# q, k and v products from a transposed copy of x, with two norms applied behind their products

## The edit

x comes in a second time, transposed by the host, and the q, k and v products read it directly; the tile xn, its transposes and the copy xnT go. The weights of these products, and of the ternary product, are centred in the setup: the mean over their input features is taken off by a product with ones, so that a product over the unnormalized input equals one over the input less its mean. The rows' inverse deviation is applied behind the product: as the scale of the relu and of the v copy on ScalarE, in the elu on VectorE, and in the addition that makes xm. The elu needs exp less 1 as one operand now, made by a further pass `em` on ScalarE. The numbers of `TIMES` are all new; the diff shows a few.

```diff
--- before.py
+++ after.py
@@ -109,47 +109,49 @@
 TIMES = {
     "pe": {
-        "A": {"t1": 2.809, "qk": 2.974, "v": 3.42, "t2": 14.078, "w1": 15.515, "w2": 17.471, "t3": 20.029,
-              "ffn": 21.004, "t4": 23.171},
+        "A": {"qk": 2.9775, "v": 3.4736, "t2": 14.7456, "w1": 15.646, "w2": 17.8716, "t3": 20.0477, "ffn": 21.1723,
+              "t4": 23.3414},
 ...
-        "M": {"z": (0.236, 1.388), "h": (0.831, 1.449), "turn": (3.355, 3.371), "back": (4.832, 4.835)},
+        "M": {"z": (0.0338, 1.4552), "h": (0.8253, 1.5428), "turn": (3.3718, 3.4266), "back": (4.8255, 4.8771)},
 ...
     "sp": {
-        "S": {"load": (-47.934, -31.777), "store": (41.702, 60.326)},
+        "S": {"load": (-46.7465, -33.167), "store": (48.1809, 69.8505), "load_t": (-38.9051, -24.3072)},
 ...
 
 
         xa = sb("xa", NJ, D)
-        xn = sb("xn", 2, D)
+        xT = sb("xT", C, T)
         a_st = sb("a_st", NT, 6)
         a_mv = sb("a_mv", NT, 2)
-        a_rs = sb("a_rs", 2, NT)
-        xnT = sb("xnT", C, P)
+        a_rs = sb("a_rs", PAIR, 2, NT)
         em = sb("em", 2 * D)
         qk = sb("qk", 2 * D)
         ve = sb("ve", D)
 ...
-        in_bank = {"t1": "a0", "qk": "a0", "v": "a1", "t2": "a1", "w1": "a1", "w2": "a0", "t3": "a0", "ffn": "a1", "t4": "a1"}
+        in_bank = {"qk": "a0", "v": "a1", "t2": "a1", "w1": "a1", "w2": "a0", "t3": "a0", "ffn": "a1", "t4": "a1"}
 ...
+            def move_in_t(s, q):
+                sp.dma_start(xT[:, :, :], dram(xt_v, s, q)).then_inc(ld_t[q].sem, 16)
 ...
+            def load_t(s, q):
+
+                if isinstance(s.t, int) and s.t + s.lag == 0 and q == 0:
+                    return
+                sp.wait_ge(A["pv"].sem, A["pv"].at(s, NT * q - 1))
+                sp.wait_ge(A["qk"].sem, A["qk"].at(s, NT * q - 1))
+                move_in_t(s, q)
 ...
             move_in(Pair(0, 0), 0)
+            move_in_t(Pair(0, 0), 0)
             sp.dma_start(cols[:, :], cols_d).then_inc(ld_a, 16)
             sp.dma_start(wqkv[:, :, :], wqkv_d).then_inc(ld_a, 16)
 ...
@@ -427,8 +440,12 @@
                 j = NT * q
                 pool.wait_ge(A["mv1"].sem, A["mv1"].at(s, j + NT - 1))
 
-                pool.wait_ge(A["xn"].sem, A["xn"].at(s, j - 1))
-                affine_tiles(a_rs, a_mv, LN1_ADD, A["neg1"], A["rs1a"], A["rs1b"], A["rs1"], s, q)
+                pool.wait_ge(A["elu"].sem, A["elu"].at(s + -1, j + NT - 1))
+                pool.wait_ge(A["v"].sem, A["v"].at(s + -1, j + NT - 1))
+                inv_sqrt(a_rs[:, q, 0], a_mv[:, :, 1], NT, LN1_ADD, A["rs1a"], A["rs1b"], s, q)
+                pool.wait_ge(A["rs1b"].sem, A["rs1b"].at(s, q))
+                nc.gpsimd.tensor_tensor(a_rs[:, q, 1], a_rs[:, q, 0], consts[:, MINUS, 0:NT], ALU.mult)\
+                    .then_inc(A["rs1"].sem, 1)
 
 ...
             def a_x2(s, j):
                 pool.wait_ge(A["mv2"].sem, A["mv2"].at(s, j))
-                pool.wait_ge(A["n2"].sem, A["n2"].at(s, j - 1))
-                affine_one(b_rs[:, 0], b_mv[:, 0], LN_ADD, A["neg2"], A["rs2a"], A["rs2b"], A["rs2"], s, j)
+                pool.wait_ge(A["x3"].sem, A["x3"].at(s, j - 1))
+                inv_sqrt(b_rs[:, 0, 0:1], b_mv[:, 0, 1:2], 1, LN_ADD, A["rs2a"], A["rs2"], s, j)
 ...
-            def a_xn(s, j):
-                i = j % NT
-
-                act.wait_ge(A["rs1"].sem, A["rs1"].at(s, j // NT))
-                act.wait_ge(A["t1"].sem, A["t1"].at(s, j - 2))
-                nc.scalar.activation(xn[:, j % 2], xa[:, j], ACT.Identity, scale=a_rs[:, 0, i:i + 1],
-                                     bias=a_rs[:, 1, i:i + 1]).then_inc(A["xn"].sem, 1)
-
-            def a_t1(s, j):
-                act.wait_ge(A["t1"].sem, A["t1"].at(s, j))
-                act.wait_ge(A["pv"].sem, A["pv"].at(s, j - 1))
-                act.wait_ge(A["qk"].sem, A["qk"].at(s, j - 1))
-                nc.scalar.activation(xnT[:, :, :], product["t1"].rearrange("p (c t) -> p c t", c=C), ACT.Copy)\
-                    .then_inc(A["e1"].sem, 1)
-
             def a_relu(s, j):
 
+                q, i = divmod(j, NT)
+                act.wait_ge(A["rs1"].sem, A["rs1"].at(s, q))
+                act.wait_ge(A["elu"].sem, A["elu"].at(s, j - 1))
                 act.wait_ge(A["qk"].sem, A["qk"].at(s, j))
-                nc.scalar.activation(em[:, :], a0[:, :], ACT.Relu, scale=-1.0).then_inc(A["relu"].sem, 1)
+                nc.scalar.activation(em[:, :], a0[:, :], ACT.Relu, scale=a_rs[:, q, 1, i:i + 1]).then_inc(A["relu"].sem, 1)
 
             def a_v(s, j):
 
                 act.wait_ge(A["pv"].sem, A["pv"].at(s, j))
                 act.wait_ge(A["kvp"].sem, A["kvp"].at(s, j - 1))
                 act.wait_ge(A["kvg"].sem, A["kvg"].at(s, 4 * j - 1))
-                nc.scalar.activation(ve[:, :], product["v"], ACT.Copy).then_inc(A["v"].sem, 1)
+                q, i = divmod(j, NT)
+                act.wait_ge(A["rs1"].sem, A["rs1"].at(s, q))
+                nc.scalar.activation(ve[:, :], product["v"], ACT.Copy, scale=a_rs[:, q, 0, i:i + 1]).then_inc(A["v"].sem, 1)
 
             def a_exp(s, j):
                 act.wait_ge(A["relu"].sem, A["relu"].at(s, j))
                 nc.scalar.activation(em[:, :], em[:, :], ACT.Exp, scale=-1.0).then_inc(A["exp"].sem, 1)
+
+            def a_em(s, j):
+                act.wait_ge(A["exp"].sem, A["exp"].at(s, j))
+                nc.scalar.activation(em[:, :], em[:, :], ACT.Copy, bias=-1.0).then_inc(A["em"].sem, 1)
 
 ...
-            def a_n2(s, j):
-                act.wait_ge(A["rs2"].sem, A["rs2"].at(s, j))
-                act.wait_ge(A["t3"].sem, A["t3"].at(s, j - 1))
-                nc.scalar.activation(n2[:, :], x2[:, j % 2], ACT.Identity, scale=b_rs[:, 0, 0:1],
-                                     bias=b_rs[:, 0, 1:2]).then_inc(A["n2"].sem, 1)
 
 ...
                     last = nc.vector.tensor_scalar(part, part, g1c[:, c:c + 1], factor * (1.0 + RMS_EPS) ** -0.5,
                                                    ALU.mult, ALU.mult)
                 step(last)
+
+            dve.wait_ge(prep_pe, 1)
+            for c in range(C):
+                nc.vector.scalar_tensor_tensor(wqkv[:, c, 0:2 * D], a0[:, :], -1.0 / D, wqkv[:, c, 0:2 * D],
+                                               ALU.mult, ALU.add)
+                last = nc.vector.scalar_tensor_tensor(wqkv[:, c, 2 * D:], pf[0][:, 0:D], -1.0 / D, wqkv[:, c, 2 * D:],
+                                                      ALU.mult, ALU.add)
+            step(last)
 
             dve.wait_ge(prep_pe, 1)
 ...
             step(nc.vector.tensor_scalar(above, w_flat, tern[:, 2:3], tern[:, 1:2], ALU.is_gt, ALU.mult))
             step(nc.vector.tensor_scalar(w_flat, w_flat, tern[:, 3:4], tern[:, 1:2], ALU.is_lt, ALU.mult))
             step(nc.vector.tensor_tensor(w_flat, above, w_flat, ALU.subtract))
+
+            dve.wait_ge(prep_pe, 2)
+            for c in range(C):
+                last = nc.vector.scalar_tensor_tensor(w12f[:, 2, c], pf[1][:, 0:D], -1.0 / D, w12f[:, 2, c],
+                                                      ALU.mult, ALU.add)
+            step(last)
             step(nc.vector.memset(tern[:, 0:1], 0.0))
             assert done[0] == N_PREP, done
 
 ...
 
             def a_elu(s, j):
 
-                dve.wait_ge(A["exp"].sem, A["exp"].at(s, j))
+                q, i = divmod(j, NT)
+                dve.wait_ge(A["em"].sem, A["em"].at(s, j))
 
                 dve.wait_ge(A["wp"].sem, A["wp"].at(s, 2 * j - 1))
                 dve.wait_ge(A["kvg"].sem, A["kvg"].at(s, 4 * j - 1))
-                nc.vector.scalar_tensor_tensor(qk[:, :], em[:, :], 1.0, a0[:, :], ALU.subtract, ALU.max)\
+                nc.vector.scalar_tensor_tensor(qk[:, :], a0[:, :], a_rs[:, q, 0, i:i + 1], em[:, :], ALU.mult, ALU.max)\
                     .then_inc(A["elu"].sem, 1)
 
             half = prod[:, :].rearrange("p (a b c) -> p a b c", a=HD // 2, b=HD)
 ...
                 dve.wait_ge(A["w2"].sem, A["w2"].at(s, j))
                 dve.wait_ge(A["xa"].sem, A["xa"].at(s, j))
                 dve.wait_ge(A["x3"].sem, A["x3"].at(s, j - 2))
-                dve.wait_ge(A["n2"].sem, A["n2"].at(s, j - 2))
+                dve.wait_ge(A["t3"].sem, A["t3"].at(s, j - 2))
                 nc.vector.tensor_tensor(x2[:, j % 2], xa[:, j], product["w2"], ALU.add).then_inc(A["x2"].sem, 1)
 
 ...
                 dve.wait_ge(A["ffn"].sem, A["ffn"].at(s, j))
 
                 dve.wait_ge(M["keep"].sem, M["keep"].at(s + -1, j))
-                nc.vector.tensor_tensor(xm[:, j], x2[:, j % 2], product["ffn"], ALU.add).then_inc(A["x3"].sem, 1)
+                dve.wait_ge(A["rs2"].sem, A["rs2"].at(s, j))
+                nc.vector.scalar_tensor_tensor(xm[:, j], product["ffn"], b_rs[:, 0, 0:1], x2[:, j % 2], ALU.mult, ALU.add)\
+                    .then_inc(A["x3"].sem, 1)
 
             def a_bn3(s, j):
 ...
         def _(pe):
             credits(pe, nc.tensor)
 
-            pe.wait_ge(prep, 3)
```

(80 more changed lines are left out.)

## The computation

```python
def _layernorm(x, axis=-1, eps=1e-05):
    m = jnp.mean(x, axis=axis, keepdims=True)
    v = jnp.var(x, axis=axis, keepdims=True)
    return (x - m) / jnp.sqrt(v + eps)

def _L0_attn_ref(x, Wq, Wk, Wv, lambda_params, g1, g2, g3, W1, W2):
    xn = _rms(x, g1)                       # 16 heads of 16 lanes
    Q, K, V = xn @ Wq.T, xn @ Wk.T, xn @ Wv.T
    pQ, pK = jax.nn.elu(Q), jax.nn.elu(K)
    Q1, Q2 = jnp.split(pQ, 2, axis=-1)
    K1, K2 = jnp.split(pK, 2, axis=-1)
    kv1 = jnp.einsum('bshe,bshd->bsed', K1, V) * SCALE     # kv2 from K2
    w1 = jnp.einsum('bshe,bsed->bshd', Q1, kv1)            # w2 from Q2, kv2
    attn = (1.0 - LAMBDA_INIT) * _rms(w1 - lmb * w2, g2)
    attn = _rms(attn.reshape(b, s_len, E), g3) + attn
    return gelu(attn @ W1.T) @ W2.T + attn

# x is (32, 512, 256)
x = x + _L0_attn_ref(_layernorm(x), ...)
x = x + _L0_ffn_ref(_layernorm(x), L0_ffn_weight)   # x @ ternary(weight).T * scale
x = x + _L1_attn_ref(_layernorm(x), ...)            # 4 layers of gated linear scans, both directions
x = x + _L1_ffn_ref(_layernorm(x), ...)             # 256 -> 1024 -> 256 with gelu
```

## Where the time went without the edit

| what | value |
|---|---|
| device time, median of 3 (lowest, highest) | 4616.35 us (4614.01, 4616.62) |
| the profiled execution's own time | 4615.0 us |
| span of the profiled execution | 4613.2 us |
| TensorE (PE) matmul busy | 4392.0 us, 95% |
| VectorE (DVE) busy | 4182.9 us, 91% |
| ScalarE (ACT) busy | 3073.5 us, 67% |
| GpSimd (POOL) busy | 2903.4 us, 63% |
| the 256 transposes of xn | 53.0 us as recorded, mean 291 ns (median 273 ns) |
| ScalarE writing xn, copying xnT, writing n2 (128 each) | 75.3, 50.8, 77.0 us |
| mean granted TensorE clock | 0.976 |

### One profiled run, no edit

The page is one execution under the profiler, slowest core; times in us unless marked ns, Lnnn a source line. Parts: engine busy times, 40 slices in busy tenths (PEclk is TensorE's granted clock), DMA queues, the critical chain, the costliest instruction groups (busy, mean ns, idle before and its releaser), DMA issues.

```text
span 4613.2 us, 67610 instructions
## 1 busy us (share of the span) xinstructions
PE 4392.0 (95%) x18178; PEld 2802.2 (61%) x18178; DVE 4182.9 (91%) x6809; ACT 3073.5 (67%) x5691; POOL 2903.4 (63%) x3620
## 2 busy tenths in 40 slices
PE   3678999999999999999999999999999999999998
PEld 1345656666666666666666666666666666666665
DVE  7999999999999999999999999999999999998442
ACT  2456777676777666767767676776767777766553
POOL 4666676676767667576765767766676766666110
PEclk7679999999999999999999999999999999999999
DMA  2000000000000000000000000000000000000000
GB/s 86 5 5 5 6 10 10 5 11 10 6 10 10 11 5 11 10 6 10 10 11 6 11 10 6 10 10 6 10 6 15 6 10 10 6 10 1 10 5 10
DMA packets 35685, 47.63 MB, mean 10 GB/s; under 512 B 1440, under 2 KB 34336, under 8 KB 34848
## 3 DMA queue, kind: packets, MB, share of 16 engines
q1 hardware_dynamic: 34368, 39.09, 2.6%
q10 hardware_dynamic: 864, 3.35, 0.2%
HBM read 25.66 MB, written 16.78 MB: 9 GB/s over the span
## 4 chain that ended last, share of the span: by engine, by line
PE 62%; DVE 24%; issue 11%; POOL 2%; ACT 1%; DVEq 0%; DMA 0%; ACTq 0%; POOLq 0%
PE pz L1036 12%; PE ph L1036 12%; PE pf L968 9%; PE a L968 7%; PE tu L1055 6%; PE pf L1092 6%; DVE prod L784 5%; DVE gh L877 3%; PE tu L1066 3%; PE tu L968 3%; DVE prod L756 3%; DVE wv L792 2%; DVE m_st L884 2%; DVE kv L768 2%; PE a L999 2%
## 5 line engine op out<-in xcount | busy, mean ns | idle before, releaser
L443 POOL TENSOR_TENSOR prod_g<-ve,qk 128x512 f32<-128x512 f32 x512 | 750.0, 1483 | 71.0 <-DVE qk L743 67.9
L1036 PE MATMUL pz<-hs,wgru 128*128 128x512 f32 x1536 | 728.5, 597 | 0.0
L1036 PE MATMUL ph<-hs,wgru 128*128 128x512 f32 x1536 | 723.0, 593 | 0.0
L877 DVE TENSOR_TENSOR_SCAN gh<-ga,gh 128x512 f32<-128x512 f32 x512 | 657.9, 1304 | 4.7
L612 ACT ACTIVATE ga<-pz,bz_half 128x512 f32<-128x512 f32 x512 | 353.1, 690 | 432.2 <-PE pz L1036 431.8
L634 ACT ACTIVATE mn<-tu,m_rs 128x256 f32<-128x256 f32 x1024 | 495.7, 563 | 209.7 <-POOL m_rs L416 207.9
L641 ACT ACTIVATE hs<-tu,cols 128x512 f32<-128x512 f32 x512 | 375.4, 784 | 348.2 <-PE tu L1066 347.8
L792 DVE TENSOR_REDUCE wv<-prod 128x128 f32<-128x2048 f32 x256 | 583.6, 2280 | 3.9
L784 DVE TENSOR_TENSOR prod<-qk,kv 128x2048 f32<-128x2048 f32 x256 | 583.6, 2280 | 0.4
L408 POOL TENSOR_TENSOR r<-r,neg_half 128x16 f32<-128x16 f32 (+1 forms) x256 | 542.3, 2118 | 20.0
L412 POOL TENSOR_TENSOR m_rs<-m_mv,consts 128x4 f32<-128x4 f32 x256 | 55.3, 216 | 756.0 <-DVE m_mv L892 750.4
(11 more groups left out here) (118 smaller groups left out, 9060.1 us busy)
## 6 DMA issues: line engine op xcount, KB each, us to landing
xa<-in_x SPq DMA_DIRECT2D x32, 512.0 KB, 3.9
out_x<-xf SPq DMA_DIRECT2D x32, 512.0 KB, 2.9
wgru<-in_wgru SPq DMA_DIRECT2D x1, 4096.0 KB, 23.9
ff<-in_ff ACTq DMA_DIRECT2D x2, 1024.0 KB, 11.8
wqkv<-in_wqkv SPq DMA_DIRECT2D x1, 768.0 KB, 7.8
w12f<-in_w12f ACTq DMA_DIRECT2D x1, 768.0 KB, 8.3
wfuse<-in_wfuse SPq DMA_DIRECT2D x1, 512.0 KB, 24.5
rows<-in_rows ACTq DMA_DIRECT2D x1, 392.0 KB, 3.3
```

The lines of the kernel that those rows point to most:

```text
L443: nc.gpsimd.tensor_tensor(first_d[:, d], v_dh[:, d].unsqueeze(2).broadcast_to([P, 2, HD, H]), k_eh.unsqueeze(1).broadcast_to([P, 2, HD, H] ...
L877: nc.vector.tensor_tensor_scan(h_t, a_t, h_t, 0.0, ALU.mult, ALU.subtract)\
L1036: last = nc.tensor.matmul(zh[z][:, :], wgru[:, v, z, i, c * P:(c + 1) * P], src[:, i], start=i == 0, stop=i == C - 1)
```

## On the chip

New time over old: 0.9932, so faster.

The kernel after took 4584.12 us (median of 4 runs, 4579.11 to 4586.19), the kernel before, on the same chip, 4615.86 us (4614.01 to 4616.62). The ratio is 0.9932, with a 95% interval of 0.9918 to 0.9945: 31.7 us less. The profiled execution took 4586.19 us, the longest of the four, so that the two traces differ by 28.9 us.

A forecast was written before the change was run, and what follows sets the result against it. From 700 us on TensorE was taken to bind, early the attention chain. From 4616 us: 25 off for transposes, 3 for waits, 7 for the head, 5 added for setup, giving 4586 us, 8 in 10 between 4562 and 4608.

The forecast's parts named there:

- TensorE's throughput counts in the steady part: From 700 us on: TensorE binds, 1488.0 busy us of 1500; before 300 us the attention chain's length counts instead.
- a pair of transposes is 0.22 us of it: Pipelined stretch: each removed pair of xn transposes takes 0.22 us; one transpose's 273 ns is latency, not to be summed.
- As a term of the sum, 25 us: Steady part: about 112 tiles (14 of 16 pairs) at 0.22 us of removed transposes each, 25 us gained.
- Waits: I count 3 us gained: TensorE at the attention banks: only the 12.4 us elu wait is notable; the new order gains 3 us.
- 7 us gained by the shorter chain: First tiles: transpose, copy and xn leave the chain, em joins; 1.2 us over some 6 tiles, 7 us gained.
- 5 us lost in the setup: Setup: column-sum product, centring and 512 KB of load cost 5 us.
- The 4.73 us before the first transpose: Head: this interval was to take up part of the 5 us lost in the setup.
- VectorE's new forms have the operands of the old ones, so it stays as it was: VectorE: new forms keep the operands' number and size, so it stays just under TensorE.
- The strongest way to the other side: Steady part: TensorE waits 0.5 us for each of 112 tiles, 56 us, giving 4642 us; slower had chance 0.09.
- the longer hold of bank a0: Attention bank: em holds a0 about 0.6 us longer, which could make TensorE wait in the new order.
- VectorE's small margin: VectorE, with a margin of only 4%, could make TensorE wait in the new order.

## Review

### Why the prediction came out right, and which of its steps did not

The main cause first. The kernel got 31.7 us faster (4615.9 to 4584.1 us) because TensorE, which is busy over 99% of the steady part, has 1.75 us less to do for each pair of sequences, and because a new order of the instructions lets it keep most of this. In the old order VectorE works without a stop for 119.8 of 271 us in each period, and what TensorE saves there it waits. The new order with the old code took 4608.8 us, the new code in the old order 4611.0 us, both together 4584.1 us. With the new code and order and the transposes put back unread, it took 4596.5 us. The period of a pair of sequences went from 271.50 us to 270.60 (order), 269.51 (norms and copy away, transposes kept) and 268.33 us (transposes away).

- **TensorE's throughput counts in the steady part, and a pair of transposes is 0.22 us of it, not the recorded 0.27 us each.** Right as a measure of work: the pipelined work of a period fell by 1.77 us for 8 tiles. As a term of the sum, 25 us, it was mis-sized: putting the transposes back cost 12.4 us in the time and 1.18 us a period, about 17 us over the 14 periods that the term counted, since part of their time falls where TensorE waits for ScalarE otherwise. And it is not to be had without the new order: in the old one the whole new code took 0.68 us off a period.
- **Waits: I count 3 us gained.** This step was much too small. TensorE's waiting and late starts fell from 4.31 to 2.90 us a period, 1.41 us, or 17 us over twelve periods. It counted the wait for the elu and left out the one for the scan, 11.3 us in the same view, and small ones ahead of the transposes of xn, 0.64 us a period. The order did it together with the code: TensorE waited for VectorE's scan and elu 23.7 us between 700 and 4300 us before, 36.1 us with the new code in the old order, and 0.5 us after. In exchange it waits 17.9 us for ScalarE's mn after, 0.7 before.
- **Head: 7 us gained by the shorter chain, 5 us lost in the setup.** The loss failed, not the gain. The first elu came 10.9 us later (39.0 against 28.1 us). The weights, now loaded behind 512 KB of transposed x, were there 5.35 us later; in seven kernels with this load it was 2.5 to 5.9 us, and that the order of the loads is the reason is argued from it. The column sums and the centring made the setup 17.2 us long instead of 6.6; without them it took 6.6 us again. So the setup lost 16 us and not 5. The four matmuls of column sums over 512 columns alone run 3.76 us, 0.85 us apart where such matmuls are 0.43 apart in the steady part, and VectorE waits 5.67 us for all of them. The shorter chain gave 5.0 us back in the first tile: the product started right behind the setup and no longer 6.0 us behind it, and its elu 0.9 us later behind the product. After the first tile the gain did not grow; the third pair was 12.5 us late, the fourth 10.6. The 4.73 us before the first transpose, which were to take up a part of the setup, were no slack: VectorE and GpSimd made the first tiles' statistics and inverse deviations in them, from 17.1 to 21.0 us, and ScalarE then xn. With the sums and the centring on one column the trace ended 8.0 us earlier, 5.9 of them there at the first elu, so the setup's cost is carried to the end.
- **VectorE's new forms have the operands of the old ones, so it stays as it was.** Wrong: the elu takes 751 ns instead of 680, the addition into xm 476 instead of 410, 1.1 us more a period for eight tiles. It did little harm: with the old forms put back in the old order the period only went from 270.82 to 270.67 us. In the new order VectorE has 3.4 us less of scan to make up for it.
- **The strongest way to the other side is the longer hold of bank a0, or VectorE's small margin.** The hold is out: without the em pass, in the old order, the period stayed (270.78 us against 270.82). VectorE is the partner that TensorE waits for, yet not by its sum over the period, which leaves it 4% of margin, but by one stretch of 119.8 us in which it has none. In the new order TensorE did not wait for it as feared.

So the time was met, 4586 against 4584 us, by luck as to its size, by two errors that cancel: some 10 us more gained in the steady part than forecast (38 us over twelve of the periods alone, against 28) and some 13 us lost in the head (11 late instead of 2 early). The direction rested on a reason that held, less work on TensorE, but only together with the new order.

### What to carry to other kernels

Work taken off the binding engine is worth its pipelined time only where that engine doesn't meet another soon after; look for the one or two places in each period where it waits, since the saving turns up there first, and for a stretch in which the other engine has no idle time, though its share over the whole period leaves some; then move the order and the work together. Work that goes from the loop into the setup is to be priced by a timeline, dependent step by dependent step: ours was 10.6 us for three small products and the work on VectorE behind them, and what we took off it came out at the end. And when a trial changes only code ahead of a loop, compare the loop's period before its result is believed.

### What the runs showed of the hardware that was not expected

A stop that came and went with edits ahead of the loop. With the centring instructions taken out ahead of the loop, TensorE stood 0.9 to 1.2 us in each round, between two instructions without a wait between them; the stop began 6 us behind the loop's branch. With the same instructions kept, made one column wide, the stop was gone and the time was 13 us lower (4573.2 against 4586.2 us, on two chips), the period 1.2 us shorter. VectorE has such a stop in every kernel here: 12.6 us over 11 rounds in the kernel before, 23.9 us in the kernel after, at another instruction. One of the latter, in the timeline of VectorE of the kernel after, whose loop branch is at 1518.59 us:

```profile
1518.79 0.66 DVE L924 TENSOR_TENSOR xf<-xr,tu 128x512 f32<-128x512 f32 x1
1521.47 1.22 DVE L899 TENSOR_TENSOR_SCAN gh<-ga,gh 128x512 f32<-128x512 f32 x1 [2.03 <-issue]
```

That it is the fetch of instructions is argued, not shown. The Trainium skill, in "Runtime: NRT & Kernel Launch", section Instruction fetch mechanics, says: "Branching breaks sequential prefetch." A taken branch outside the window makes the engine wait for a fetch, by that section. The traces agree so far as the stop comes once a round behind the branch, and goes when the instructions ahead of the loop are as many as before.

Scans and GpSimd. A scan of 512 elements takes 1.21 us, but 1.69 us in 91 of 414 cases of the kernel before. All of the 91 began while GpSimd's addition into xa was running. They meet in a fixed way: the addition begins 0.35 us behind one scan and takes 1.40 us, against 0.73 us where it meets no scan; it ends 0.52 us behind that scan. The next scan, begun meanwhile, is 0.48 us longer. GpSimd's product of 512, begun during this long scan, takes 2.19 us in the mean against 1.27 for the others. The 104 scans that overlap the addition and still take 1.23 us had all begun before it. The Trainium skill, in "SBUF — State Buffer", section SBUF: two separate sides, says that VectorE, with two SBUF inputs, and GpSimd take one shared pair of ports by an exclusive lock for the whole instruction. The runs agree: whoever came first keeps its time, and the other is longer by about what was left of the first. In the new order no scan is long, with the old code as with the new, and GpSimd's product falls from 1483 to 1305 ns in the mean. But the engines still meet elsewhere. In the kernel after the addition into xa takes 2.41 us in 65 of 104 cases, all of them overlapping VectorE's product of qk and kv, and 1.78 us in the mean; GpSimd is busy 190.6 us a period, against 187.0 before, with fewer instructions.
